# Two transformer layers on one core: first pipeline's mixes, value bias and k rounding rewritten, later sums widened, and loads, statistics and stores moved across the seams between stages

## The chip, the cores and the metric

One core of a Trainium2 chip runs the whole kernel. The metric is device time in microseconds (us) of one execution, as the median of several runs. Engines are named as in the profile: PE is TensorE (matrix products), DVE is VectorE, ACT is ScalarE, POOL is GpSimd, and SP is the queue from which nearly all transfers are issued.

## The reference, cut to what matters

The input x has 8 sequences of 512 tokens and 128 channels. Each of two layers adds attention (16 heads of 8 channels, causal) and a feed-forward part to x, both computed from the layer norm of x.

```python
xn = _layernorm(x)
x = x + L0_attn(xn) + L0_ffn(xn)
xn = _layernorm(x)
x = x + L1_attn(xn) + L1_ffn(xn)

# L0 feed-forward (token shift)
xr = mu_r * xn + (1 - mu_r) * xn_prev
xk = mu_k * xn + (1 - mu_k) * xn_prev
out = sigmoid(xr @ W_r.T) * (square(relu(xk @ W_k.T)) @ W_v.T)
# L0 attention: scores times a gate per head (from the sequence's mean), softmax, @ v, @ wo.T + bo
# L1 attention: gelu of rotated q and k, v from a latent of 32 channels, @ wo + bo
# L1 feed-forward: blockwise FP4 quantization of x, weights and h; silu(gate) * up; down
```

The softmax weights of a query add up to one, so a bias on v comes out of attention unchanged, and then goes through the output weights.

## The kernel before

The kernel is one program of stages. Each stage is a block: every engine has a list of instructions in written order, semaphores order them across engines, and a block ends when all engines have ended their lists. The stages are:

1. `layer0_front` ("front 0"): layer norm, q, k, v, gates and feed-forward of layer 0. It is a pipeline over the 8 sequences. In turn n the PE does `keys(n)`, `values(n)`, `channel(n)`, `receptance(n)`, `transpose_xn(n+1)`, `later_sums(n)`, `queries(n-1)`, `feed(n)`. DVE does `gate_mix(n-1)`, `add_values(n)`, `rest_k(n)`, one part of `quantize_weights` (FP4 weights of layer 1, one part a turn), `mixes(n+1)`, `split_k(n)`, `scale_q(n-1)`. POOL squares relu(k) (`c_ka`), takes the rest of q after rounding (`c_qrest`), adds the feed-forward output to x in two steps (`c_mixb`, then `x`) and makes the third part of q. q and k are kept as three bf16 parts each (`c_qp`, `c_kp`), which SP stores to memory (`q_img`, `k_img`).
2. `attention` of layer 0 ("attention 0"): 32 quads of four heads. An "a" pass computes the scores for the row maxima (PE into `a_ring`, DVE reduces into `a_nmax`), a "b" pass computes them again with the maxima subtracted (`a_nrows`), ACT takes exp (`a_probs`), POOL masks, PE multiplies by v (`a_ps_o`). The first 12 units of the "a" pass come ahead of everything. SP loads quad q+4 in quad q; the first four quads are loaded at the block's start. POOL's `split_max` makes three bf16 parts of each quad's maxima with eight instructions. `add_x` adds a sequence's output to x.
3. `layer_norm_stats`: 32 `bn_stats`, one for each tile of 128 tokens, then the square root and `rstd`, `shift`.
4. `layer1_front` ("front 1"): layer 1's pipeline over 8 sequences, with the tables `rot`, `wkv`, `bkv`, `wv` loaded at its start; every engine but POOL waits for them (`w_in`). DVE's `add_values` ends a turn; PE's `latent` of the next turn waits for it (`v_ready`).
5. `attention` of layer 1 ("attention 1"), then a block of its own in which SP stores x to `out` with 8 transfers.

The order is written by hand everywhere. The mixes of front 0 are:

```python
line.step(nc.vector.tensor_scalar(kept_k[:, :], now, colb[:, 3:4], None, ALU.mult))
line.step(nc.vector.tensor_scalar(kept_r[:, :], now, colb[:, 2:3], None, ALU.mult))
line.settle()
nc.vector.scalar_tensor_tensor(xk[:, :], before, omm[:, 1:2], kept_k[:, :], ALU.mult, ALU.add).then_inc(s["mixed"], 1)
nc.vector.scalar_tensor_tensor(xr[:, :], before, omm[:, 0:1], kept_r[:, :], ALU.mult, ALU.add).then_inc(s["mixed"], 1)
```

## Time and profile before

| | |
|---|---|
| median of 3 runs | 899.92 us (899.12 to 903.66) |
| profiled execution, its own time | 900.55 us |
| span of its trace | 898.5 us, granted PE clock 0.894 of full speed |
| busy: PE, DVE, ACT, POOL | 720.4, 708.2, 533.7, 464.9 us |
| span of attention 0 and attention 1 | 262.4 and about 261 us |

The span is measured from the first to the last instruction. A busy share is an average over stages with different limits, so the rows further down are taken stage by stage. A row of the timeline gives start, duration, engine, line, operation and operands, and in brackets how long the engine sat idle before it and who ended that.

### The profile page before, as it was taken

The page shows a single profiled execution, that of the slowest core. Times are in us where ns is not written, and L with a number is a line of the kernel's source. Part 1 is how long each engine was busy: PE and PEld are TensorE (multiplying, and loading weights), DVE is VectorE, ACT ScalarE, POOL GpSimd, SP SyncE. Part 2 cuts the span into 40 slices and gives each one's busy share as a digit, 9 for nine tenths or more (in the row PEclk, how much of TensorE's full clock was granted, in tenths as well). Part 3 has the DMA queues.
Part 4 walks back from the last instruction along what each step waited for, and adds up shares of the span by engine and source line. Part 5 has one row for each costly group of instructions (what it writes and reads, how often), then busy time and mean ns, then how long its engine had stood idle before and what let it go on. Part 6 is the DMA issues. An engine that isn't in the chain of part 4 may idle for free. (4 is left out here: it accounts for less than half of the span.)

```text
span 898.5 us, 23651 instructions
## 1 busy us (share of the span) xinstructions
PE 720.4 (80%) x9473; PEld 384.4 (43%) x9473; DVE 708.2 (79%) x1027; ACT 533.7 (59%) x806; POOL 464.9 (52%) x1195
## 2 busy tenths in 40 slices
PE   3796824999999999965777887764799999999994
PEld 2585611344444444432344444444244444444442
DVE  5679926898999999834799999983888888888861
ACT  2565420777777777844455555551377777777782
POOL 2235662676667666731344444441376656665671
PEclk9999965799999999986889888886589999999996
DMA  6023352122121222000021111112222111111103
GB/s 187 36 100 113 115 185 87 57 57 57 57 57 56 57 57 57 21 2 25 1 87 56 69 70 71 70 71 101 60 57 56 56 57 56 57 57 55 53 10 93
DMA packets 62652, 59.50 MB, mean 66 GB/s; under 512 B 10160, under 2 KB 57808, under 8 KB 62544
## 3 DMA queue, kind: packets, MB, share of 16 engines
q1 hardware_dynamic: 61680, 56.95, 20.0%
q8 instruction: 75, 1.23, 0.6%
q10 hardware_dynamic: 864, 1.05, 0.5%
q14 instruction: 33, 0.27, 0.1%
HBM read 29.92 MB, written 27.26 MB: 64 GB/s over the span
## 5 line engine op out<-in xcount | busy, mean ns | idle before, releaser
L937 DVE TENSOR_REDUCE a_nmax<-a_ring 128x2 f32<-128x1024 f32 (+3 forms) x448 | 393.3, 910 | 50.9 <-PE a_ring L820 45.4
L1016 ACT ACTIVATE a_probs<-a_ring 128x1024 f32<-128x1024 f32 x320 | 325.9, 1022 | 104.2 <-PE a_ring L837 101.3
L1111 POOL TENSOR_SCALAR_AFFINE_SELECT a_probs<-a_probs 128x256 f32<-128x256 f32 (+1 forms) x448 | 190.8, 440 | 128.2 <-ACT a_probs L1016 127.4
L853 PE MATMUL a_ps_o<-a_probs,a_vh 128*25 128x256 f32 (+2 forms) x2560 | 189.4, 388 | 0.0
L808 PE MATMUL a_ring<-kh,qm 48*64 48x512 bf16 (+3 forms) x2048 | 136.3, 322 | 42.6 <-DMA qm<-q_img 20.7
L837 PE MATMUL a_ring<-qm,kh 51*64 51x512 bf16 (+3 forms) x2048 | 135.0, 319 | 7.8 <-DMA qm<-a_nrows 6.3
L837 PEld LDWEIGHTS a_ring<-qm,kh 51*64 51x64 bf16 x2048 | 42.8, 105 | 110.0 <-issue 66.6
L808 PEld LDWEIGHTS a_ring<-kh,qm 48*64 48x64 bf16 x2048 | 53.1, 110 | 82.7 <-ACT a_probs L1016 30.7
L820 PE MATMUL a_ring<-amask,identb 64*64 64x128 bf16 (+2 forms) x1280 | 86.8, 240 | 0.0
L853 PEld LDWEIGHTS a_ps_o<-a_probs,a_vh 128*25 128x25 f32 x2560 | 53.9, 102 | 59.0 <-POOL a_probs L1111 17.6
L1412 ACT ACTIVATE f_act_g<-f_ps_g 128x352 f32<-128x352 f32 x32 | 14.9, 465 | 53.8 <-PE f_ps_u L1291 53.8
L1081 POOL TENSOR_TENSOR a_nparts<-a_nmax,ones 128x8 bf16<-128x8 f32 x128 | 23.3, 204 | 44.0 <-DVE a_nmax L951 26.2
L820 PEld LDWEIGHTS a_ring<-amask,identb 64*64 64x64 bf16 x1280 | 40.3, 114 | 10.9 <-issue 0.5
L692 POOL TENSOR_TENSOR c_ka<-c_kr 128x512 f32<-128x512 f32 x8 | 8.4, 1052 | 66.9 <-ACT c_kr L431 66.9
L1024 ACT ACTIVATE a_nrows<-a_ps_w 48x128 bf16<-48x128 bf16 x64 | 16.8, 262 | 41.6 <-PE a_ps_w L865 40.0
L1573 POOL TENSOR_TENSOR f_kc<-f_kc,f_ks 128x512 f32<-128x512 f32 x8 | 19.3, 2413 | 42.2 <-DVE f_ks L1483 42.2
L1275 PE MATMUL f_ps_r<-f_xt,w 128*128 128x512 f32 x64 | 41.0, 775 | 0.0
L1195 POOL TENSOR_TENSOR f_xy<-f_xy,f_xsc 128x512 f32<-128x512 f32 x8 | 11.1, 1391 | 57.2 <-DVE f_xy L1476 57.2
L1290 PE MATMUL f_ps_g<-f_wg,f_xqt 128*128 128x352 f32 x64 | 27.0, 504 | 13.7 <-DVE f_h L1502 13.5
L1299 PE MATMUL f_ps_h<-ident,f_hy 128*128 128x128 f32 (+1 forms) x96 | 20.6, 335 | 21.5 <-ACT f_ht L1420 11.4
L987 DVE TENSOR_TENSOR x<-x,a_ring 128x512 f32<-128x512 f32 x16 | 11.0, 687 | 29.0 <-PE a_ring L889 29.0
L1419 ACT ACTIVATE f_ht<-f_ps_h 128x256 f32<-128x256 f32 x32 | 12.2, 382 | 33.8 <-PE f_ps_h L1299 33.6
(226 smaller groups left out, 1232.4 us busy)
## 6 DMA issues: line engine op xcount, KB each, us to landing
kh<-k_img SPq DMA_DIRECT2D x128, 96.0 KB, 2.2
qm<-q_img SPq DMA_DIRECT2D x128, 96.0 KB, 2.2
k_img<-c_kp SPq DMA_DIRECT2D x8, 384.0 KB, 2.3
q_img<-c_qp SPq DMA_DIRECT2D x8, 384.0 KB, 3.0
q_img<-f_qp SPq DMA_DIRECT2D x8, 384.0 KB, 2.5
k_img<-f_kp SPq DMA_DIRECT2D x8, 384.0 KB, 2.3
x<-in_x SPq DMA_DIRECT2D x8, 256.0 KB, 7.8
k_img<-c_kp SPq DMA_DIRECT2D x8, 256.0 KB, 2.6
```

The costliest lines, as they stand in the source:

```text
L808: nc.tensor.matmul(ps[64 * half:64 * half + 64, r, at:at + (i + 1) * P], qm[rows, im, ab, i * P + 64 * half:i * P + 64 * half + 64], kh[ro ...
L820: last = nc.tensor.matmul(out, identb[rows, rows], mask, start=False, stop=True, skip_group_check=True)
L837: last = nc.tensor.matmul(ps[64 * half:64 * half + 64, r, at:at + T - j * P], kh[rows, im, ab, j * P + 64 * half:j * P + 64 * half + 64], ...
L853: last = nc.tensor.matmul(ps_o[32 * k:32 * k + OW + VW, c0:c1], vh[:, j, 8 * (m // 2 % 2) + 2 * k + m % 2, :], probs[:, m % 2, v, r, c0 + ...
L937: nc.vector.tensor_reduce(out, ins, AX.X, ALU.max, negate=True).then_inc(s["a_reduced"], 1)
L1016: nc.scalar.activation(probs[:, m % 2, v, :, :].rearrange("p r t -> p (r t)"), ring[:, SLOT["b", g], :, :].rearrange("p r t -> p (r t)"), ...
L1081: line.step(nc.gpsimd.tensor_tensor(part(0)[:, r], nm[:, r], one[:, r], ALU.mult))
L1111: nc.gpsimd.affine_select(diagonal, diagonal, [[0, diagonal.shape[1]], [1, P]], ALU.is_ge, 0.0, base=0, channel_multiplier=-1).then_inc(s[ ...
L1275: nc.tensor.matmul(ps_r[k % 2][:, :], w1[:, k, :], xt[:, :], start=True, stop=True).then_inc(s["r_mm"], 1)
L1290: nc.tensor.matmul(ps_g[:, 0:INNER], xqt[:, t * P:t * P + P], wg[:, 0:INNER], start=True, stop=True)
L1299: done = nc.tensor.transpose(ps_h[0:w, k * P:k * P + P], hy[:, m % 2, t * INNER + at:t * INNER + at + w], ident[:, :])
L1573: nc.gpsimd.tensor_tensor(kc[:, :], kc[:, :], ks[:, :], ALU.add).then_inc(s["k_sum"], 1)
```

## The change

- Front 0, mixes: `moved = now - before` once, then xk and xr are each `moved * mu + before`: three DVE instructions in place of four.
- Value bias: v is copied from PSUM without its bias, by ACT (`copy_values`), in both fronts. The bias goes once through the output weights (`project_bias` on DVE, `project_biases` on PE, `add_projected` on DVE) and is added to the row bias `rowb`. That row is added to x by POOL's `add_bias` in both attentions; so POOL's `c_mixb` goes from front 0.
- k: ACT rounds k with its bias straight from PSUM; the copy `kf` goes, and DVE's `rest_k` reads PSUM.
- The square of relu(k) moves from POOL to ACT.
- Later sums: ten 128-column products of a turn become one of 512 columns, one of 256 and one of 128. For them POOL adds tiles of v (`c_vsum`, two adds of 128 columns a turn).
- `split_max`: four POOL instructions of 16 elements in place of eight of 8; `nmax` has another layout.
- Seams: the first four quads of each attention are loaded by SP at the end of the front ahead of it (`load_quad`, `PRELOADED`); the tables of layer 1 are loaded in front 0; the `bn_stats` run inside attention 0 (`tile_stats`, `LATE_STATS`); x is stored by sequence inside attention 1 (`store_out`).

The last two pieces below are SP's and DVE's in `layer1_front`, the others `layer0_front`'s and `attention`'s.

```diff
-                    line.step(nc.vector.tensor_scalar(kept_k[:, :], now, colb[:, 3:4], None, ALU.mult))
-                    line.step(nc.vector.tensor_scalar(kept_r[:, :], now, colb[:, 2:3], None, ALU.mult))
-                    line.settle()
-                    nc.vector.scalar_tensor_tensor(xk[:, :], before, omm[:, 1:2], kept_k[:, :], ALU.mult, ALU.add).then_inc(s["mixed"], 1)
-                    nc.vector.scalar_tensor_tensor(xr[:, :], before, omm[:, 0:1], kept_r[:, :], ALU.mult, ALU.add).then_inc(s["mixed"], 1)
...
+                    line.step(nc.vector.tensor_tensor(moved[:, :], now, before, ALU.subtract))
+                    line.settle()
+                    nc.vector.scalar_tensor_tensor(xk[:, :], moved[:, :], colb[:, 3:4], before, ALU.mult, ALU.add).then_inc(s["mixed"], 1)
+                    nc.vector.scalar_tensor_tensor(xr[:, :], moved[:, :], colb[:, 2:3], before, ALU.mult, ALU.add).then_inc(s["mixed"], 1)
...
-                    nc.vector.tensor_tensor(krest[:, :], kf[:, :], kp[:, m % 2, 0, :], ALU.subtract).then_inc(s["k_rest"], 1)
+                    nc.vector.scalar_tensor_tensor(krest[:, :], ps_k[:, :], colb[:, 1:2], kp[:, m % 2, 0, :], ALU.add, ALU.subtract).then_inc(s["k_rest"], 1)
...
+                def copy_values(m):
+                    act.wait_ge(s["v_mm"], m + 1)
+                    nc.scalar.activation(v_all[:, m, :], ps_v[:, :], ACT.Identity).then_inc(s["v_ready"], 1)
...
+                def square(m):
...
+                    nc.scalar.activation(ka[:, :], kr[:, :], ACT.Square).then_inc(s["ka_ready"], 1)
...
-                        nc.gpsimd.tensor_tensor(ka[:, :], kr[:, :], kr[:, :], ALU.mult).then_inc(s["ka_ready"], 1)
+                        nc.gpsimd.tensor_tensor(vsum[:, n % 2, 1, :], v_all[:, n, 2 * D:3 * D], v_all[:, n, 3 * D:4 * D], ALU.add).then_inc(s["v_summed"], 1)
+                        pool.wait_ge(s["v_summed"], 2 * n + 1)
+                        nc.gpsimd.tensor_tensor(vsum[:, n % 2, 0, :], vsum[:, n % 2, 1, :], v_all[:, n, D:2 * D], ALU.add).then_inc(s["v_summed"], 1)
...
+                    if n == NB:
+                        sp.wait_ge(s["consts"], 1)
+                        sp.wait_ge(k_stored[2], STORED)
+                        sp.wait_ge(q_stored[2], STORED)
+                        for m in range(PRELOADED):
+                            load_quad(sp, m, q_img, k_img, qm, kh, qk_in)
...
+LATE_STATS = {(QUADS - 2, 1): 0, (QUADS - 2, 2): 1, (QUADS - 1, 0): 2, (QUADS - 1, 1): 3, (QUADS, 0): 4, (QUADS, 1): 5,
+              (QUADS, 4): 6, (QUADS + 2, 4): 7}
...
+                def store_out(n):
+                    sp.wait_ge(s["x_added"], base["x_added"] + n + 1)
+                    sp.dma_start(out[n].rearrange("(t p) d -> p t d", p=P), x[:, TT * n:TT * n + TT, :]).then_inc(stored, 16)
...
+                    if m == NB - 1:
+                        for i in range(PRELOADED):
+                            load_quad(sp, i, q_img, k_img, qm, kh, qk_in)
...
-                        add_values(n + 1)
```

On POOL, one steady turn of front 0 stands in these rows before (the first names what is written, behind the arrow what is read):

```order
L692 TENSOR_TENSOR c_ka<-c_kr 128x512
L696 TENSOR_TENSOR c_qrest<-c_qf,c_qp 128x512
L703 TENSOR_TENSOR c_mixb<-c_mix,rowb 128x512
L706 TENSOR_TENSOR x<-x,c_mixb 128x512
L710 TENSOR_TENSOR c_qp<-c_qrest,c_qp 128x512
```

and in these now:

```order
L731 TENSOR_TENSOR c_vsum<-v_all 128x128
L733 TENSOR_TENSOR c_vsum<-c_vsum,v_all 128x128
L737 TENSOR_TENSOR c_qrest<-c_qf,c_qp 128x512
L742 TENSOR_TENSOR x<-x,c_mix 128x512
L746 TENSOR_TENSOR c_qp<-c_qrest,c_qp 128x512
```

Two instructions of 512 columns are gone and two of 128 columns stand at the turn's start; the other three keep their order.

On DVE, front 0 from `gate_mix(1)` to the mixes' end (turn 2, whose part of `quantize_weights` is the three small rows) reads before:

```order
L563 TENSOR_TENSOR c_mix<-c_ps_f,c_r 128x512
L539 TENSOR_TENSOR v_all<-c_ps_v,rowb 128x512
L546 TENSOR_TENSOR c_krest<-c_kf,c_kp 128x512
L617 TENSOR_SCALAR wsc<-c_wam 128x70
L619 RECIPROCAL c_wam<-wsc 128x70
L621 TENSOR_SCALAR c_wam<-c_wam 128x70
L531 TENSOR_SCALAR c_kept_k<-c_xt,colb 128x512
L532 TENSOR_SCALAR c_kept_r<-c_xt,colb 128x512
L534 SCALAR_TENSOR_TENSOR c_xk<-c_xt,c_omm,c_kept_k 128x512
L535 SCALAR_TENSOR_TENSOR c_xr<-c_xt,c_omm,c_kept_r 128x512
```

and now:

```order
L602 TENSOR_TENSOR c_mix<-c_ps_f,c_r 128x512
L585 SCALAR_TENSOR_TENSOR c_krest<-c_ps_k,colb,c_kp 128x512
L656 TENSOR_SCALAR wsc<-c_wam 128x70
L658 RECIPROCAL c_wam<-wsc 128x70
L660 TENSOR_SCALAR c_wam<-c_wam 128x70
L566 TENSOR_TENSOR c_moved<-c_xt 128x512
L568 SCALAR_TENSOR_TENSOR c_xk<-c_moved,colb,c_xt 128x512
```

The addition of the value bias is gone, the rest of k reads PSUM, and one subtraction stands where two scalings stood.

On SP, the end of front 0 and the start of attention 0 (each `kh`/`qm` row is two transfers of one quad) read now:

```order
L163 DMA k_img<-c_kp 128x512
L156 DMA q_img<-c_qp 128x3x512
L156 DMA q_img<-c_qp 128x2x512
L156 DMA q_img<-c_qp 128x512
L171 DMA kh<-k_img 48x2x512 x2
L171 DMA qm<-q_img 48x2x512 x2
L171 DMA kh<-k_img 48x2x512 x2
L171 DMA qm<-q_img 48x2x512 x2
L171 DMA kh<-k_img 48x2x512 x2
L171 DMA qm<-q_img 48x2x512 x2
L171 DMA kh<-k_img 48x2x512 x2
L171 DMA qm<-q_img 48x2x512 x2
```

and behind them the last two sequences' q stores, three transfers each, then the block's end. Before, these 16 loads were the first of the attention's block; now they are ahead of the last six q stores in the same queue.

Of the kernel before, what the change touches and what calls it, by code (L numbers as in the profile page):

```python
# [68 lines left out]
def build(nc, a, out):  # L69
# [8 lines left out]
    with ctx:  # L78
# [11 lines left out]
        colb = sb("colb", [P, 8])  # L90
# [7 lines left out]
        shift = sb("shift", [P, NB * TT])  # L98
        qk_in = [sem(f"qk_in{i}") for i in range(IMAGES)]
# [5 lines left out]

        layer0_front(nc, sem, a, x, ones, ident, tri, identb, amask, kh, rowb, colb, w0, w1, nlater, gpos, wy, wsc,
                     v_all, later, q_img, k_img)
        attention(nc, sem, 0, x, qm, kh, ident, identb, amask, w0[:, 3, :], gpos, nlater, v_all, later,
                  q_img, k_img, ones, qk_in, rowb, signals)
        layer_norm_stats(nc, sem, x, rstd, shift)  # L110
        layer1_front(nc, sem, a, x, rstd, shift, ident, rowb, colb, w1, wy, v_all, q_img, k_img)
        attention(nc, sem, 1, x, qm, kh, ident, identb, amask, w1[:, 4, :], gpos, nlater, v_all, later,
                  q_img, k_img, ones, qk_in, rowb, signals)


        with nc.Block() as blk:
            @blk.sync
            def _(sp):
                stored = sem("stored")
                for b in range(NB):  # L120
                    sp.dma_start(out[b].rearrange("(t p) d -> p t d", p=P),
                                 x[:, TT * b:TT * b + TT, :]).then_inc(stored, 16)
                sp.wait_ge(stored, NB * 16)


def layer_norm_stats(nc, sem, x, rstd, shift):

    with ExitStack() as c:
        half = c.enter_context(nc.sbuf_tensor("e_half", [P, NB * TT, 6], F32))
        msum, diff, var, root = [c.enter_context(nc.sbuf_tensor("e_" + k, [P, NB * TT], F32)) for k in ("msum", "diff", "var", "root")]  # L130
        stats, step, var_ready, sqrt_ready = sem("e_stats"), sem("e_step"), sem("e_var_ready"), sem("e_sqrt_ready")
        with nc.Block() as blk:
            @blk.vector
            def _(dve):
                line = Line(dve, step)
                for i in range(NB * TT):
                    nc.vector.bn_stats(half[:, i, :], x[:, i, :]).then_inc(stats, 1)
# [36 lines left out]

STORED = 16 * 3

# [4 lines left out]
def layer0_front(nc, sem, a, x, ones, ident, tri, identb, amask, kh, rowb, colb, w0, w1, nlater, gpos, wy, wsc,  # L181
                 v_all, later, q_img, k_img):
# [4 lines left out]
    with ExitStack() as c:  # L187
# [3 lines left out]
        def bank(name):  # L191
            return c.enter_context(nc.psum_tensor("c_" + name, [P, 512], F32))

        half = sb("half", [P, NB * TT, 6])
# [19 lines left out]
        mix, mixb = sb("mix", [P, T]), sb("mixb", [P, T])  # L214
# [6 lines left out]
                 "xn_ready xn_read xt_ready mixed q_mm k_mm v_mm r_mm c_mm f_mm l_mm q_ready k_ready v_ready "  # L221
                 "r_ready kr_ready ka_ready l_read mix_ready mix_read q_round k_round q_rest k_rest k_split q_split "
                 "x_done").split()
        s = {k: sem("c_" + k) for k in names}
        q_stored, k_stored = [[sem(f"c_{k}_stored{e}") for e in range(2)] for k in "qk"]
        x_in = [sem(f"c_x_in{b}") for b in range(NB)]
        with nc.Block() as blk:
            @blk.sync
            def _(sp):
# [21 lines left out]

            @blk.tensor
            def _(pe):
# [36 lines left out]

                def transpose_xn(m):
# [7 lines left out]
                def keys(m):  # L299
                    pe.wait_ge(s["xt_ready"], m + 1)  # L300
                    if m > 0:
                        pe.wait_ge(s["k_ready"], m)
# [29 lines left out]
                def later_sums(m):  # L332
                    pe.wait_ge(s["v_ready"], m + 1)
                    if m > 0:
                        pe.wait_ge(s["l_read"], m)
                    for i in range(TT):
                        for j in range(i, TT):
                            done = nc.tensor.matmul(ps_l[:, i * P:i * P + P], tri[:, 1, :] if i == j else ones[:, :],
                                                    v_all[:, m, j * D:j * D + D], start=(j == i), stop=(j == TT - 1))
                    done.then_inc(s["l_mm"], 1)  # L340
# [11 lines left out]
                for n in range(NB + 1):  # L352
                    if n < NB:
# [6 lines left out]
                        channel(n)  # L360
                        if n == 1:
# [17 lines left out]
            def _(act):  # L379
# [21 lines left out]
                def bias_k(m):  # L401
                    act.wait_ge(s["k_mm"], m + 1)
                    if m > 0:
                        act.wait_ge(s["k_rest"], m)
                    nc.scalar.activation(kf[:, :], ps_k[:, :], ACT.Identity, bias=colb[:, 1:2]).then_inc(s["k_ready"], 1)

                def round_k(m):
                    act.wait_ge(s["k_ready"], m + 1)
                    if m > 1:
                        act.wait_ge(k_stored[m % 2], m // 2 * STORED)  # L410
                    nc.scalar.activation(kp[:, m % 2, 0, :], kf[:, :], ACT.Identity).then_inc(s["k_round"], 1)
# [15 lines left out]
                def relu(m):  # L427
# [3 lines left out]
                    nc.scalar.activation(kr[:, :], ps_c[:, :], ACT.Relu).then_inc(s["kr_ready"], 1)  # L431

# [1205 lines left out]
```

## Rows read from the trace of the kernel before

**Rows 1.** Windows of the two attentions: busy us (instructions) by engine, PE clock, DMA.

```profile
137.05:399.44 262.39, 237.66 (x4160) 111.33 (x4160) 220.31 (x313) 182.22 (x249) 165.68 (x579) 0.94 0.18 52
628.32:889.09 260.77, 236.40 (x4160) 111.62 (x4160) 210.96 (x264) 181.71 (x217) 156.75 (x520) 0.94 0.17 50
```

**Rows 2.** Timeline of one steady turn of front 0, 99.5 to 111.6.

```profile
99.57 0.67 DVE L563 TENSOR_TENSOR c_mix<-c_ps_f,c_r 128x512 f32<-128x512 f32 x1
...
101.58 0.69 DVE L546 TENSOR_TENSOR c_krest<-c_kf,c_kp 128x512 f32<-128x512 f32 x1 [0.74 <-ACT c_kp L411]
...
102.11 1.06 POOL L692 TENSOR_TENSOR c_ka<-c_kr 128x512 f32<-128x512 f32 x1 [4.33 <-ACT c_kr L431]
102.19 2.16 DVE L633 TENSOR_TENSOR wy<-wy,c_wp 128x1120 f32<-128x1120 f32 x1
102.41 0.60 ACT L399 ACTIVATE c_xt<-c_ps_t 128x512 f32<-128x512 f32 x1
...
103.13 2.24 POOL L696 TENSOR_TENSOR c_qrest<-c_qf,c_qp 128x512 f32<-128x512 f32 x1
...
104.28 1.38 DVE L531 TENSOR_SCALAR c_kept_k<-c_xt,colb 128x512 f32<-128x512 f32 x1
...
105.33 1.46 POOL L703 TENSOR_TENSOR c_mixb<-c_mix,rowb 128x512 f32<-128x512 f32 x1
...
106.86 1.33 POOL L706 TENSOR_TENSOR x<-x,c_mixb 128x512 f32<-128x512 f32 x1
107.11 1.64 DVE L534 SCALAR_TENSOR_TENSOR c_xk<-c_xt,c_omm,c_kept_k 128x512 f32<-128x512 f32 x1
...
108.15 1.60 POOL L710 TENSOR_TENSOR c_qp<-c_qrest,c_qp 128x512 bf16<-128x512 f32 x1
108.67 1.64 DVE L535 SCALAR_TENSOR_TENSOR c_xr<-c_xt,c_omm,c_kept_r 128x512 f32<-128x512 f32 x1
...
111.55 0.67 DVE L563 TENSOR_TENSOR c_mix<-c_ps_f,c_r 128x512 f32<-128x512 f32 x1
```

**Rows 3.** All eight `gate_mix` of front 0: duration min/median/max ns, first and last start.

```profile
L563 DVE TENSOR_TENSOR c_mix<-c_ps_f,c_r x8: 672/674/692, 36.2 to 122.3; 128x512 f32<-128x512 f32 x8
```

**Rows 4.** Timeline of the seam between front 0 and attention 0.

```profile
121.51 12.61 SPq L165 DMA_DIRECT2D q_img<-c_qp  x9
...
137.05 0.81 SPq L1150 DMA_DIRECT2D kh<-k_img  x2
...
140.64 0.64 PE L808 MATMUL a_ring<-kh,qm 48*64 48x512 bf16 x4 [16.11 <-DMA qm<-q_img]
```

**Rows 5.** Timeline of the seam between attention 0 and front 1.

```profile
399.75 6.28 DVE L137 BATCH_NORM_STATS2 e_half<-x 128x6 f32<-128x128 f32 x32 [0.32 <-PEq L777]
...
408.23 0.37 SPq L1236 DMA_DIRECT2D f_rot<-in_rot  x1
...
412.89 1.65 ACT L1354 ACTIVATE f_xn<-x,shift,rstd 128x128 f32<-128x128 f32 x4 [5.56 <-DMA f_wv<-in_wv]
```

**Rows 6.** Timeline of a steady turn of front 1, 502.4 to 520.6.

```profile
502.61 2.59 POOL L1195 TENSOR_TENSOR f_hy<-f_hy,f_hsc 128x1408 f32<-128x1408 f32 x1 [1.56 <-DVE f_hy L1498]
...
503.28 1.89 PE L1269 MATMUL f_ps_lv<-f_xt,f_wkv 128*32 128x512 f32 x2 [1.42 <-DVE v_all L1506]
...
504.79 0.45 DVE L1175 TENSOR_SCALAR f_xsc<-f_xam 128x32 f32<-128x32 f32 x1
...
509.02 1.44 POOL L1195 TENSOR_TENSOR f_xy<-f_xy,f_xsc 128x512 f32<-128x512 f32 x1 [3.82 <-DVE f_xy L1476]
...
511.20 0.60 PE L1262 MATMUL f_ps_t<-ident,f_xy 128*128 128x128 f32 x4
...
520.57 0.52 DVE L1502 TENSOR_TENSOR f_h<-f_act_g,f_ps_u 128x352 f32<-128x352 f32 x1 [1.33 <-ACT f_act_g L1412]
```

**Rows 7.** Timeline: start of attention 1 and the stores at the end.

```profile
624.74 0.81 SPq L1150 DMA_DIRECT2D kh<-k_img  x2
...
628.32 0.64 PE L808 MATMUL a_ring<-kh,qm 48*64 48x512 bf16 x4 [4.59 <-DMA qm<-q_img]
...
889.37 5.99 SPq L121 DMA_DIRECT2D out<-x  x8
```

**Rows 8.** DMA issues: KB each, us from issue to landing.

```profile
out<-x SPq DMA_DIRECT2D x8, 256.0 KB, 3.6
```

More of the change, by code:

```diff
@@ L172, in store_k, with load_quad, stored_by, stored_count @@
         sp.dma_start(slots[:, at:at + many, :], parts[:, 0:many, :]).then_inc(stored, 16)
-STORED = 16 * 3
+def load_quad(sp, m, q_img, k_img, qm, kh, qk_in):
+    im, n, h = m % IMAGES, m // 4, 2 * (m % 4)
+    for img, dst in ((k_img, kh), (q_img, qm)):
+        for r in range(2):
+            sp.dma_start(dst[64 * r:64 * r + QKR, im, :, :],
+                         img[n][8 * r + h:8 * r + h + 2].rearrange("a r t -> r a t")).then_inc(qk_in[im], 16)
+STORED = 16 * 3
+PRELOADED = 4
+LAT = 32
+def stored_by(n):
+    return 2 if n == 0 else n % 2
+def stored_count(n):
+    return 0 if n == 0 else (n - 1) // 2 * STORED
 GROUPS = ((0, 2), (2, 6), (6, 8))
 def layer0_front(nc, sem, a, x, ones, ident, tri, identb, amask, kh, rowb, colb, w0, w1, nlater, gpos, wy, wsc,
-                 v_all, later, q_img, k_img):
+                 v_all, later, q_img, k_img, qm, qk_in, half, rot, wkv, bkv, wv):
     DH = D // 2
@@ L335, in later_sums @@
                         pe.wait_ge(s["l_read"], m)
[L336 to L340, printed above, removed]
+                    nc.tensor.matmul(ps_l[:, :], tri[:, 1, :], v_all[:, m, :], start=True, stop=False, skip_group_check=True)
+                    pe.wait_ge(s["v_summed"], 2 * m + 2)
+                    nc.tensor.matmul(ps_l[:, 0:2 * P], ones[:, :], vsum[:, m % 2, 0:2, :].rearrange("p i d -> p (i d)"), start=False, stop=False,
+                                     skip_group_check=True)
+                    nc.tensor.matmul(ps_l[:, 2 * P:3 * P], ones[:, :], v_all[:, m, 3 * P:4 * P], start=False, stop=True,
+                                     skip_group_check=True).then_inc(s["l_mm"], 1)
                 def feed(m):
@@ L470, in _ @@
                             root_var(2)
+                        copy_values(n)
                         if n == 1:
@@ L474, in _ @@
                         sigmoid(n)
+                        square(n)
                         if n + 1 < NB:
@@ L655, in _ @@
                 variance(2)
-                add_values(0)
                 scale_shift(2)
@@ L747, with attention @@
            "outt_ready": OCTETS, "outt_read": OCTETS, "post_step": OCTETS, "share_ready": 2 * OCTETS, "w_read": OCTETS,
-           "outputs_ready": OCTETS, "heads_read": NB, "headst_ready": NB, "wo_done": NB, "x_added": NB, "bias_added": 0}
-def attention(nc, sem, layer, x, qm, kh, ident, identb, amask, wo, gpos, nlater, v_all, later, q_img, k_img, ones, qk_in, rowb, s):
+           "outputs_ready": OCTETS, "heads_read": NB, "headst_ready": NB, "wo_done": NB, "x_added": NB, "bias_added": NB}
+def attention(nc, sem, layer, x, qm, kh, ident, identb, amask, wo, gpos, nlater, v_all, later, q_img, k_img, ones, qk_in, rowb, s,
+              half, stats, out):
     L = f"a{layer}_"
@@ L1156, in place_max @@
                                      nrows[24 * r:24 * r + 24, :]).then_inc(s["nrows_in"], 16)
-                for m in range(4):
-                    load_qk(m)
                 place_max(0)
@@ L1412, in silu, with copy_values @@
                     nc.scalar.activation(act_g[:, t % 2, :], ps_g[:, 0:INNER], ACT.Silu).then_inc(s["silu_ready"], 1)
+                def copy_values(m):
+                    act.wait_ge(s["v_mm"], m + 1)
+                    nc.scalar.activation(v_all[:, m, :], ps_lv[:, :], ACT.Identity).then_inc(s["v_ready"], 1)
                 def copy_h(m, t):
@@ L1457, in _ @@
                         silu(n + 1, 2)
+                        copy_values(n + 1)
                         if n + 2 < NB:
```

217 lines of the change are left out of this document (105 added, 112 removed).

## Prediction, before the changed kernel was run

> **What bounds the kernel now.** I read the page's slices first (to find the stages), then windows of each stage, then the timeline of one steady turn of each front and of each seam. They give four kinds of time.
>
> The two attentions take 262.4 and 260.8 us, 58% of the 898.5 (the first window begins with the block, the second with PE's first product), and PE is busy 237.7 and 236.4 of them [rows 1]. DVE follows with 220 and 211, POOL with 166 and 157. PE work sets them, and the change removes none of it.
>
> Front 0 goes in turns of 11.98 us, from one `gate_mix` (99.57) to the next (111.55) [rows 2]. DVE has no gap but the 0.74 ahead of `c_krest`, so it bounds the turn. But look at how long its instructions last. POOL's `c_qrest` ends at 105.37, and `c_kept_k`, begun at 104.28, ends 0.29 later; POOL's `x` ends at 108.19, and `c_xk`, begun at 107.11, ends 0.56 later; `c_qp` ends at 109.75 and `c_xr` 0.56 later. It goes the other way too: `wy` ends at 104.35, and `c_qrest`, begun at 103.13, then needs 1.02 more. So the two engines take turns. An instruction's duration there is the other engine's remaining work plus its own 0.3 (scaling), 0.6 (two-source) or 1.1 to 1.2 (POOL). Work taken from POOL is therefore work taken from DVE's path.
>
> Front 1 goes in turns of about 24 us. DVE is the busiest engine, but PE stands still 1.42 us for `add_values` at the turn's start, and DVE stands still 1.33 us for PE's and ACT's chain at 520.57 [rows 6].
>
> The seams: PE's first product of attention 0 comes 3.59 us after the block's start (137.05 to 140.64) [rows 4]; from the start of the statistics to front 1's first normalization pass 13.14 us [rows 5]; attention 1 repeats the 3.58 us, and the stores begin at 889.37 and end at 898.5 [rows 7].
>
> **Front 0, a turn.** I replay the turn of [rows 2] with the new lists, setting `gate_mix` to zero.
> - ACT: rounding k straight from PSUM saves one pass, so the rounded k is there 0.63 earlier and `c_krest` can start at 1.38 (it was 2.01). `copy_values` and the square add about 0.5 each between rounding and `c_xt`, which was written at 2.84 to 3.44: now to about 3.8. ACT has 14 instructions in a turn; at the 0.60 of `c_xt` that is at most 8.4 us, so it does not bound.
> - DVE: `c_krest` to 2.05, `wy` behind it.
> - POOL: the two `c_vsum` are not in the trace. The nearest row is `c_ka`, 1.06 for 512 columns [rows 2]; 128 columns cost between a quarter of it and all of it, and I take 0.35 as near the quarter plus a start. First sum 1.95 to 2.3, `wy` 2.3 to 3.5, second sum to 3.8, `c_qrest` to 4.95, `c_moved` (two-source, 0.6) to 5.55, `x` to 6.7, `c_xk` to 7.3, third part of q to 8.4, `c_xr` to 9.0. What follows `c_xr` is unchanged: from its end (110.31) to the next `gate_mix` (111.55) 1.24 [rows 2].
>
> That makes 10.2 against 11.98: 1.8 less a turn. From the first to the last `gate_mix` there are seven turns in 86.1 us [rows 3], the first with the gates' softmax and the last without mixes; both lose something like it (POOL has nothing left to take turns with in the first), so 7 x 1.8 = 12.6. Bounds: if the engines hardly met, only the removed instructions of DVE (the wait's 0.63, and 2.1: the 2.83 from `c_kept_k`'s start to `c_xk`'s against some 0.7 for one subtraction) would count: 2.7 a turn, 19; if a sum cost POOL the whole 1.06, 0.5 a turn, 3.5.
>
> Here a rule can be weighed. By the Trainium skill, SBUF — State Buffer, "Two separate sides", DVE and POOL share a port pair as an exclusive lock, taken by DVE's instructions with two SBUF inputs or in a 2-port mode. By it `c_moved`, `c_xk` and `c_xr` still queue with POOL, which gives the 10.2; adding up DVE's own changes with the old durations would give 9.3 a turn and 6 us more gain in all. The trace agrees with the rule.
>
> The wide later sums take some 0.7 us of PE in a turn away, and the bias products add four passes once. PE waits in every turn for `c_xr`, so both cost nothing; were that cover gone, 0.7 a turn would be gained. The tables add four transfers to SP's queue ahead of the first k store, which waits for a whole first turn. The waits that SP now has ahead of the preloads are for sequence 0's stores, six turns old.
>
> **Seam to attention 0.** The drain after the last turn loses `c_mixb` (1.3). But on SP 16 loads stand ahead of the last six q stores; two take 0.81, so they hold the queue for 6.5 us or a little more. The q stores of the last three sequences occupied it from 121.51 to 134.12, nine issues that mostly waited for their data [rows 4]; the loads fill that wait, and the last six then go out back to back, 1 to 2 us late. I set this against the 1.3: zero. PE then starts at once instead of after 3.59: 3.5 gained. Front 0 and seam: **16.1**.
>
> **Attentions.** `split_max` halves on POOL, whose masks PE does not wait for; `add_bias` comes to attention 0, 8 times. Attention 1 has it already: from its first product it takes 260.8, and attention 0 from its own (140.64 to 399.44) 258.8 [rows 1, 4], though attention 0 has more to do. I take half of these 2 us as the price, **1.0**, with bounds of 3 gained and 5 lost (8 times 0.6 of DVE waiting its turn). The statistics of sequences 0 to 6 lie where DVE has run out of reductions: hidden; if not, they would cost 5.5.
>
> **Seam to front 1.** From the last `add_x` to front 1's first normalization it was 13.46 (13.14 and the block's 0.32). Of the 32 statistics 4 remain in it, 0.87 with their start. Then come the block's 0.32, the 2.2 from the statistics' end (406.03) to the next block (408.23), and 0.3 since the statistics no longer cover the square root's table load; the 4.66 of waiting for tables go. That is 3.7 in place of 13.46. PE's nine weight transposes now stand in front of the first transpose of x, some 0.5 us. Gained: **9.3** (8 to 10) [rows 5].
>
> **Front 1.** `add_values` (0.68) leaves DVE, but what gains? POOL's `f_hy` runs to 505.20, and DVE's `f_xsc`, begun at 504.79, ends at 505.24: it waited its turn. Coming 0.6 earlier it would wait 0.6 longer. What gains is PE: its latent starts 1.4 earlier. POOL's `f_xy` ends at 510.46 and PE transposed it at 511.20, being busy; that 0.66 moves through gate, silu and the DVE wait of 1.33 at 520.57 [rows 6]. So 0.66 in seven turns and 0.6 in the last: **5.2**. Bounds: 0 (another waiter shows up) and 8 x 1.3 = 10.
>
> **Seam to attention 1.** The preloads start after sequence 6's stores, a turn before they are needed: 3.58 go, **3.4**.
>
> **End.** The seventh store goes out in the tail, the eighth at about 889.1: issue 0.5 and landing 2.6 to 3.6 [rows 8] end at 892.4, against 898.5: **6.1**. By the Trainium skill, DMA: Bandwidth & Descriptors, "Anatomy of one DMA", 2 us plus bytes over 436 GB/s give 2.6 for 256 KB, which would make it 6.5.
>
> **Sum.** 16.1 + 9.3 + 5.2 + 3.4 + 6.1 - 1.0 = 39.1. The span becomes 859.4, and with the 2.05 us around it (900.55 - 898.5) the time 861.4. The profiled execution lay 0.6 above the median of the runs (899.92), so the median should be **861**.
>
> **Rivals.** A change of this kernel below 0.5% (4.5 us) can't be told from none.
> 1. The forecast, 60%; its own range is 852 to 870, from the bounds of the fronts (-6 to +8) and of attention.
> 2. The engines stop meeting. `c_xt` arrives before POOL takes `c_qrest`, and a turn goes to ACT's 8.4 us: 3.6 x 7 = 25 instead of 12.6, and front 1 gives 1.3 a turn, 5 more: 861 - 17 = 844; half of it 852. The many free microseconds of POOL speak for it, the strict alternation in [rows 2] against. 14%.
> 3. The fronts don't follow. POOL's chain of sum, rest, sum becomes the turn's bound, or the 16 loads hold the last stores back by their whole 7.3: half of front 0's gain and all of front 1's go, 8 + 5.2 = 13: 874; either alone 866 to 869. 17%.
> 4. Attention pays. `add_bias` and the statistics delay DVE at the ring, 4 + 5.5: 870. 6%.
> 5. Slower than before. The new layout makes `split_max` dear: POOL becomes attention's bound. A quad takes 262/32 = 8.2 us with POOL busy 5.2 of them [rows 1]. To lose the 39 gained elsewhere it must add 0.6 us to each of 64 quads beyond the 3.0 that are free, 3.6 in four instructions, 0.9 each: from there it decides. Eight such instructions and seven masks share POOL's 5.2 now, which speaks against. At 1.0 each the time would be 861 + 64 x 1.0 = 925. 2%. As much again, 1%, for no change to within 0.5%.
>
> The range that leaves out no more than 2 in 10 is 849 to 873. Faster by over 0.5%: 0.96, within: 0.01, slower: 0.03.
>
> **What would show it.** Front 0: `gate_mix` to `gate_mix` 10.2 us, DVE instructions still ending 0.3 to 0.6 behind POOL's. PE's first product of attention 0 within 1 us of the block's start, near 125. From that product attention 0 takes 260, attention 1 261. From the last `add_x` to front 1's first normalization 3.7. Front 1's turn 23.3. The last store issued 0.3 after the last `add_x`, its landing the end. The forecast is wrong if a front's turn is bound by another engine than DVE with POOL, or if the attention's quads change.

## The result, and the profile after

The changed kernel takes 874.83 us (median of 4 runs, 874.33 to 875.39) where the kernel before took 901.31 in the same session (4 runs, 899.12 to 903.66): a ratio of 0.970, with a 95% interval of 0.968 to 0.973. It is faster by 26.5 us. I had forecast 861 with a range of 849 to 873, so the gain was a third smaller than forecast and the time lies just above the range. The profiled execution has a span of 873.7 us, 24.8 below the 898.5 of before.

The first step is to find the stage where the forecast fails. Read the boundaries off both traces and subtract:

| stage | before, us | after, us | gained | forecast |
|---|---|---|---|---|
| front 0 and seam, to PE's first product of attention 0 | 140.64 | 125.57 | 15.1 | 16.1 |
| attention 0, to the end of the last `add_x` | 258.80 | 258.34 | 0.5 | -1.0 |
| seam to front 1's first normalization | 13.45 | 3.63 | 9.8 | 9.3 |
| front 1, to the end of its last `add_down` | 211.57 | 222.64 | **-11.1** | **5.2** |
| seam to PE's first product of attention 1 | 3.86 | 0.32 | 3.5 | 3.4 |
| attention 1 | 260.77 | 260.45 | 0.3 | 0 |
| end, behind the last `add_x` | 9.4 | 2.8 | 6.7 | 6.1 |

Six of the seven rows hold to within 1.5 us. Front 1 has one instruction more on ACT in a turn and one less on DVE, and takes 11 us longer.

**Front 0.** All eight `gate_mix`, which answer [rows 3], and a steady turn, which answers [rows 2] (timeline: start, duration, engine, line, operation, and the idle time before it):

```profile
L602 DVE TENSOR_TENSOR c_mix<-c_ps_f,c_r x8: 674/676/692, 36.0 to 107.6; 128x512 f32<-128x512 f32 x8
```

```profile
89.12 0.68 DVE L602 TENSOR_TENSOR c_mix<-c_ps_f,c_r 128x512 f32<-128x512 f32 x1
...
91.14 1.51 DVE L672 TENSOR_TENSOR wy<-wy,c_wp 128x1120 f32<-128x1120 f32 x1
...
91.54 1.42 POOL L733 TENSOR_TENSOR c_vsum<-c_vsum,v_all 128x128 f32<-128x128 f32 x1
...
92.92 1.15 POOL L737 TENSOR_TENSOR c_qrest<-c_qf,c_qp 128x512 f32<-128x512 f32 x1
92.93 1.69 DVE L566 TENSOR_TENSOR c_moved<-c_xt 128x512 f32<-128x512 f32 x1 [0.29 <-ACT c_xt L429]
...
94.03 1.72 POOL L742 TENSOR_TENSOR x<-x,c_mix 128x512 f32<-128x512 f32 x1
...
94.66 1.65 DVE L568 SCALAR_TENSOR_TENSOR c_xk<-c_moved,colb,c_xt 128x512 f32<-128x512 f32 x1
```

The turn is 10.00 us (89.12 to 99.12); the replay had said 10.2. The engines still take turns: the second sum, of 128 columns, ends 0.31 behind `wy`; `c_moved` ends 0.55 behind `c_qrest`, `c_xk` 0.56 behind `x`.

**Seams.** SP and PE at the seam to attention 0, which answers [rows 4], then the seam to front 1 [rows 5], then attention 1's start and the end [rows 7]:

```profile
110.68 1.06 SPq L171 DMA_DIRECT2D kh<-k_img  x2
...
117.51 1.18 SPq L171 DMA_DIRECT2D qm<-q_img  x2
118.74 4.08 SPq L156 DMA_DIRECT2D q_img<-c_qp  x6
...
125.57 0.64 PE L849 MATMUL a_ring<-kh,qm 48*64 48x512 bf16 x4 [16.70 <-PEq L238]
...
383.94 0.87 DVE L1033 BATCH_NORM_STATS2 half<-x 128x6 f32<-128x128 f32 x4
...
387.54 1.65 ACT L1400 ACTIVATE f_xn<-x,shift,rstd 128x128 f32<-128x128 f32 x4 [0.91 <-PEq L125]
...
609.49 0.69 DVE L1565 TENSOR_TENSOR x<-x,f_ps_d 128x512 f32<-128x512 f32 x1 [9.76 <-PE f_ps_d L1354]
610.50 0.41 PE L849 MATMUL a_ring<-kh,qm 48*64 48x512 bf16 x4 [1.05 <-PEq L1278]
...
870.98 0.38 SPq L1193 DMA_DIRECT2D out<-x  x1
```

PE no longer waits for loads at either attention, 4 statistics are left of 32, and one store of 8 is left behind the last `add_x`. What is not nothing is SP's 8 us of loads, from 110.68 on, ahead of the last six q stores.

**The attentions**, windows as in [rows 1]: PE's work is what it was, POOL's fell by 8 and by 15 us (fewer, larger instructions in `split_max`), and the spans did not follow.

```profile
125.57:383.91 258.34, 237.91 (x4160) 110.73 (x4160) 224.55 (x341) 182.41 (x249) 157.50 (x459) 0.94 0.17 47
610.50:870.95 260.45, 234.85 (x4160) 110.89 (x4160) 211.52 (x265) 181.52 (x217) 141.59 (x395) 0.95 0.19 53
```

**Front 1**, where the time went. Here is PE in a steady turn, which answers [rows 6]:

```profile
504.46 1.04 PE L1316 MATMUL f_ps_lv<-f_xt,wkv 128*32 128x512 f32 x2
505.44 1.98 PE L1322 MATMUL f_ps_r<-f_xt,w 128*128 128x512 f32 x4
507.92 0.55 PE L1346 MATMUL f_ps_h<-ident,f_hy 128*128 128x128 f32 x3 [0.50 <-POOL f_hy L1242]
509.58 0.55 PE L1346 MATMUL f_ps_h<-ident,f_hy 128*128 128x128 f32 x3 [1.10 <-ACT f_ht L1470]
...
513.18 1.12 PE L1309 MATMUL f_ps_t<-ident,f_xy 128*128 128x128 f32 x4 [2.39 <-POOL f_xy L1242]
514.09 3.62 PE L1322 MATMUL f_ps_r<-f_xt,w 128*128 128x512 f32 x4
517.51 1.38 PE L1337 MATMUL f_ps_g<-f_wg,f_xqt 128*128 128x352 f32 x2
```

and before the same instructions, with the last wait of the turn, behind which the next latent and its 1.42 [rows 6] follow:

```profile
505.09 3.78 PE L1275 MATMUL f_ps_r<-f_xt,w 128*128 128x512 f32 x4
...
511.64 1.88 PE L1275 MATMUL f_ps_r<-f_xt,w 128*128 128x512 f32 x4
513.36 0.76 PE L1290 MATMUL f_ps_g<-f_wg,f_xqt 128*128 128x352 f32 x2
...
524.42 0.86 PE L1290 MATMUL f_ps_g<-f_wg,f_xqt 128*128 128x352 f32 x2 [1.39 <-DVE f_h L1502]
```

Compare the durations of equal instructions. The four passes of `f_ps_r` took 3.78 at the turn's start and 1.88 behind the transposes before; now it is 1.98 and 3.62. The granted clock says the same (windows: length, busy us of PE, PEld, DVE, ACT, POOL, then the clock as a share of 2.4 GHz). Before:

```profile
503.30:508.70 5.40, 5.40 (x7) 1.57 (x8) 5.12 (x11) 3.23 (x6) 1.90 (x1) 0.50 0.00 0
...
511.20:514.60 3.40, 3.40 (x15) 1.97 (x14) 3.26 (x5) 1.96 (x3) 1.61 (x2) 1.00 0.02 5
```

and after:

```profile
504.50:507.40 2.90, 2.90 (x7) 0.78 (x6) 2.87 (x5) 2.80 (x4) 2.12 (x1) 1.00 0.00 0
...
510.80:513.20 2.40, 0.02 (x1) 0.02 (x1) 2.37 (x5) 0.00 (x0) 1.51 (x2) 0.74 0.00 0
513.20:518.90 5.70, 5.70 (x11) 3.14 (x12) 4.83 (x6) 1.88 (x2) 2.27 (x2) 0.51 0.00 0
```

Before, PE stood still 1.39 and then 1.42 us, did the latent and the first rotated products at half clock (1.2 GHz), where nobody was waiting for them, and came to the transposes of `f_xy` without a gap and at 2.4 GHz. Now the latent starts early and at full clock, as I had forecast, so PE has done its work early, stands still 0.50, 1.10 and 2.39 us, and the clock falls in that last gap, just before the transposes, on which the turn hangs. From their start to the first gate product it is 4.33 us (513.18 to 517.51) where it was 2.16 (511.20 to 513.36). The turns on either side of this one have the same gaps, but their clock rises again sooner, and there it is 3.8 us. A turn that took 24 us takes 25 or 26 now.

### The profile page after: what moved, and what is told of

The parts are those of the page before. It is cut to its first block and busy times, and to the rows that moved or that the text cites. A ratio compares the mean times of both kernels' runs of the same rounds, so it can differ in the third digit from the quotient of the medians.

```text
span 873.7 us, 23179 instructions
## 1 busy us (share of the span) xinstructions
PE 713.4 (82%) x9365; PEld 371.7 (43%) x9365; DVE 691.1 (79%) x1006; ACT 538.6 (62%) x822; POOL 432.1 (49%) x947
## 5 line engine op out<-in xcount | busy, mean ns | idle before, releaser
L1337 PE MATMUL f_ps_g<-f_wg,f_xqt 128*128 128x352 f32 x64 | 29.5, 547 | 13.8 <-DVE f_h L1552 13.7
L1552 DVE TENSOR_TENSOR f_h<-f_act_g,f_ps_u 128x352 f32<-128x352 f32 x32 | 16.5, 517 | 28.0 <-ACT f_act_g L1458 27.9
L1242 POOL TENSOR_TENSOR f_xy<-f_xy,f_xsc 128x512 f32<-128x512 f32 x8 | 11.1, 1391 | 46.8 <-DVE f_xy L1526 46.8
L731 POOL TENSOR_TENSOR c_vsum<-v_all 128x128 f32<-128x128 f32 x8 | 3.7, 459 | 61.6 <-ACT v_all L433 61.6
L1127 POOL TENSOR_TENSOR a_nparts<-a_nmax,ones 128x16 bf16<-128x16 f32 x64 | 14.2, 221 | 36.5 <-DVE a_nmax L993 21.9
```

Of the source, the lines that this page charges most:

```text
L1337: nc.tensor.matmul(ps_g[:, 0:INNER], xqt[:, t * P:t * P + P], wg[:, 0:INNER], start=True, stop=True)
```

## The experiments

### Is it the clock in front 1?

The theory says: moving the copy of v from DVE to ACT let PE start early, PE idled later in the turn, and its clock was low where the turn hangs on it. The rivals: SP's new waits and loads, or the path (ACT's extra pass, and `f_xsc`, which now takes 1.04 beside POOL's `f_hy` in place of 0.45). Four kernels, timed together.

**The copy back on DVE**, alone (only the calls are shown; the copy itself multiplies by one):

```diff
-                        copy_values(n + 1)          # ACT, behind the third silu
...
+                        copy_values(n + 1)          # DVE, ahead of gated(n + 1, 3)
                         gated(n + 1, 3)
```

> The changed kernel, but in front 1 DVE copies v out of PSUM again, at the old place ahead of the fourth f_h, with an instruction of the old shape (times one in place of plus the bias, so every value is right). ACT's copy of front 1 goes. Theory C (the clock): from one gelu of q to the next a steady turn of front 1 took 24.0 us before and 25.0 or 26.1 in the changed kernel, because PE's latent starts 1.4 earlier at full clock, ends earlier, and PE then idles 2.39 ahead of the transposes of f_xy and does them and the next products at half clock (1.12, 3.62 and 1.38 us against 0.60, 1.88 and 0.76). Then this kernel has turns of 24.0 again and gives some 10 us: about 865. Theory S (front 1 lost its time to the new waits of SP for each turn's stores): turns stay at 25 to 26, 875.

863.91 us (863.08 to 865.81; ratio 0.959, 0.956 to 0.962). 11 us came back with one instruction more on the busiest engine. All of SP's new waits and loads are still in this kernel, so they are not the cause.

```profile
503.20 3.78 PE L1322 MATMUL f_ps_r<-f_xt,w 128*128 128x512 f32 x4
...
509.26 0.60 PE L1309 MATMUL f_ps_t<-ident,f_xy 128*128 128x128 f32 x4
509.70 1.88 PE L1322 MATMUL f_ps_r<-f_xt,w 128*128 128x512 f32 x4
```

The slow products are back at the turn's start and the quick ones behind the transposes.

**A wait added**, and nothing else:

```diff
                 def latent(m):
                     pe.wait_ge(s["xt_ready"], m + 1)
                     if m > 0:
                         pe.wait_ge(s["v_ready"], m)
+                        pe.wait_ge(s["h_tile"], 4 * m)
```

> The changed kernel with one wait more and nothing else: in front 1 PE's latent of the next turn waits also for the fourth f_h of this turn, so it starts about 0.4 us later than it did in the kernel before and some 1.5 us later than in the changed one. Theory C (the clock): the late start brings the products of the turn's start closer to the transposes of f_xy, the clock is up when these come, the turn is 24.0 or shorter in place of 25 to 26, and an added wait makes the kernel faster by about 10 us: 865. Theory P (what hurts is a longer path over ACT's extra 0.59 us pass and DVE's f_xsc, which takes 1.04 in place of 0.45 beside POOL's f_hy): the added wait can only cost, 875 to 880.

862.73 us (861.44 to 865.32; ratio 0.957, 0.954 to 0.961): 12 us faster than without the wait. The path theory allowed only a loss. The copy is ACT's here as in the changed kernel, so neither ACT's pass nor DVE's missing instruction is to blame.

```profile
499.31 1.88 PE L1317 MATMUL f_ps_lv<-f_xt,wkv 128*32 128x512 f32 x2 [1.25 <-DVE f_h L1553]
501.13 3.78 PE L1323 MATMUL f_ps_r<-f_xt,w 128*128 128x512 f32 x4
...
507.24 0.60 PE L1309 MATMUL f_ps_t<-ident,f_xy 128*128 128x128 f32 x4
```

**Two products without use**, in PE's gap:

```diff
+                    if ahead and behind:
+                        pe.wait_ge(s["xt_ready"], n + 2)
+                        for _ in range(2):
+                            nc.tensor.matmul(ps_t[:, :], ident[:, :], xt[:, :], start=True, stop=True)
                     if ahead:
                         transpose_xq(n + 1)
```

> The changed kernel with two products more in each turn of front 1: of 512 columns, into the bank that the transposes of f_xy fill afterwards, ahead of PE's wait for f_xy; their values are overwritten. PE idles 2.39 us there, and at full clock such a product takes about 0.95, so the two fit in. Theory C (the clock): PE's clock stays up, the transposes, the second pair of rotated products and the first gate take 0.60, 1.88 and 0.76 instead of 1.12, 3.62 and 1.38, 2.9 us less a turn, of which 2 or more reach the turn: 860 to 866. Theory P (the path, not the clock): work without use gives nothing, 875 to 877.

859.74 us (859.33 to 860.33; ratio 0.954, 0.951 to 0.956), the best of the four:

```profile
506.33 1.88 PE L1376 MATMUL f_ps_t<-f_xt,ident 128*128 128x512 f32 x4
508.88 0.66 PE L1309 MATMUL f_ps_t<-ident,f_xy 128*128 128x128 f32 x4 [0.67 <-POOL f_xy L1242]
509.38 1.88 PE L1322 MATMUL f_ps_r<-f_xt,w 128*128 128x512 f32 x4
511.10 0.76 PE L1337 MATMUL f_ps_g<-f_wg,f_xqt 128*128 128x352 f32 x2
```

```profile
508.90:511.80 2.90, 2.90 (x11) 1.73 (x12) 2.83 (x4) 1.88 (x2) 2.28 (x2) 1.00 0.02 6
```

The gap of 2.39 is 0.67 now, and the clock stays at 1.00 through the transposes and the products behind them. The turn is 23.4 us, the last five times (455.28, 478.66 and so on to 572.18). That is the 23.3 I had forecast, with both starts early; but it took work that computes nothing.

**This part of the change alone**, in the kernel before (layer 1's value bias is left out, since this kernel adds it nowhere):

```diff
                         silu(n + 1, 2)
+                        copy_values(n + 1)          # ACT
...
-                        add_values(n + 1)           # DVE
                         gated(n + 1, 3)
```

> The kernel before with one part of the change alone: in front 1 ACT copies v between the third silu and the copy of f_xt, and DVE's add_values goes (the value bias of layer 1 is left out). Theory C (the clock): this alone turns 24.0 us a turn into 25 to 26, seven times: the kernel before becomes about 10 us slower, 911. My prediction's step said the opposite, 0.66 a turn gained, 5 us faster, 895. Theory S (the new SP waits or loads did it): 895 to 900.

911.31 us (910.4 to 913.06) beside 901.25 of the kernel before, a ratio of 1.011 (1.008 to 1.014): 10 us slower. The part that I had put at 5 us gained costs 10 by itself. The last gelu of q comes 175.3 us after the first, as in the changed kernel (175.5) and not as before (165.1):

```profile
L1379 ACT ACTIVATE f_qf<-f_qc x8: 629/630/631, 435.1 to 610.4; 128x512 f32<-128x512 f32 x8
```

### Front 0: what is a turn made of?

These are built on the kernel with the filler products (859.74 us, turns of 10.0 us in front 0) and change nothing else. They were timed in another session than that kernel; the kernel before took 901.25 in its session and 901.68 in theirs.

**Later sums narrow again**: ten products on PE, POOL's two `c_vsum` gone.

```diff
-                        nc.gpsimd.tensor_tensor(vsum[:, n % 2, 1, :], v_all[:, n, 2 * D:3 * D], v_all[:, n, 3 * D:4 * D], ALU.add).then_inc(s["v_summed"], 1)
...
-                        nc.gpsimd.tensor_tensor(vsum[:, n % 2, 0, :], vsum[:, n % 2, 1, :], v_all[:, n, D:2 * D], ALU.add).then_inc(s["v_summed"], 1)
...
+                    for i in range(TT):
+                        for j in range(i, TT):
+                            done = nc.tensor.matmul(ps_l[:, i * P:i * P + P], tri[:, 1, :] if i == j else ones[:, :],
+                                                    v_all[:, m, j * D:j * D + D], start=(j == i), stop=(j == TT - 1))
```

> Built on the kernel with the two filler products (859.7 us), like the next three; only front 0 differs. The ten narrow products for the later sums come back on PE and POOL's two c_vsum go. In the changed kernel's turn of 10.00 us the second sum, 128 columns, lasts 1.42 us (it ends when DVE's wy does) and holds c_qrest behind it until 94.07; DVE's c_moved, begun at 92.93, then lasts 1.69, and the two mixes 1.65 and 1.64, each ending behind a POOL instruction. Theory M (the two engines' meetings set the turn): without the sums POOL is a step ahead all through the turn, c_moved and c_xk are done in 0.7 each, the turn is 8 to 9 us, and the kernel 7 to 14 us faster: 846 to 853. Theory A (the sums are paid by DVE's turns for 0.35 each only): 0.7 a turn, 855. Theory P (PE's ten products, some 0.7 us a turn more, are then in the way): 860 or more.

851.84 us (850.01 to 854.63; ratio 0.946, 0.943 to 0.949), 8 us better. The turn is 8.47 us:

```profile
84.70 1.28 POOL L734 TENSOR_TENSOR x<-x,c_mix 128x512 f32<-128x512 f32 x1
84.79 2.38 DVE L671 TENSOR_TENSOR wy<-wy,c_wp 128x1120 f32<-128x1120 f32 x1
...
87.09 0.68 DVE L565 TENSOR_TENSOR c_moved<-c_xt 128x512 f32<-128x512 f32 x1
87.15 1.64 POOL L738 TENSOR_TENSOR c_qp<-c_qrest,c_qp 128x512 bf16<-128x512 f32 x1 [1.16 <-ACT c_qp L452]
...
87.80 1.53 DVE L567 SCALAR_TENSOR_TENSOR c_xk<-c_moved,colb,c_xt 128x512 f32<-128x512 f32 x1
...
89.25 0.74 DVE L568 SCALAR_TENSOR_TENSOR c_xr<-c_moved,colb,c_xt 128x512 f32<-128x512 f32 x1
```

POOL is a step ahead: `x` is done before DVE comes to the mixes. `c_moved` and `c_xr`, 1.69 and 1.64 us in the changed kernel, take 0.68 and 0.74. What still meets a POOL instruction is `wy` (2.38 for 1.51) and `c_xk`. PE is busy 8.19 us of this turn of 8.47, so PE is now near to setting it. The wide sums, a saving on PE, cost the kernel 8 us by two small additions on POOL.

**The square back on POOL**, behind the two sums:

```diff
-                    nc.scalar.activation(ka[:, :], kr[:, :], ACT.Square).then_inc(s["ka_ready"], 1)
...
+                        nc.gpsimd.tensor_tensor(ka[:, :], kr[:, :], kr[:, :], ALU.mult).then_inc(s["ka_ready"], 1)
```

> Built on the kernel with the filler products (859.7 us). The square of relu(k) goes back from ACT to POOL, behind the two sums. Theory M (POOL's work lies on the turn because the engines take turns): c_ka was 1.06 us on POOL, seven turns, 7 us slower: 867; a little less if c_xt comes 0.5 earlier from ACT. Theory A (POOL has room, 49 us busy in 125): no change, 860, or faster by ACT's 0.5 a turn, 856.

867.65 us (866.01 to 870.12), 8 us slower. A steady turn, from one `gate_mix` (81.34) to the next (92.27), is 10.9 us. POOL goes from one instruction to the next, and most of them take turns with one of DVE's:

```profile
86.59 1.60 POOL L734 TENSOR_TENSOR c_qrest<-c_qf,c_qp 128x512 f32<-128x512 f32 x1
88.15 1.72 POOL L739 TENSOR_TENSOR x<-x,c_mix 128x512 f32<-128x512 f32 x1
```

Moving the square to ACT was worth some 0.9 us a turn.

**Four mixes again**:

```diff
-                    line.step(nc.vector.tensor_tensor(moved[:, :], now, before, ALU.subtract))
+                    line.step(nc.vector.tensor_scalar(kept_k[:, :], now, colb[:, 3:4], None, ALU.mult))
+                    line.step(nc.vector.tensor_scalar(kept_r[:, :], now, colb[:, 2:3], None, ALU.mult))
```

> Built on the kernel with the filler products (859.7 us). The mixes have four instructions again, two scalings and two sums, in place of one subtraction and two sums. By the prediction's replay the scalings cost 0.3 each beside or behind POOL where the subtraction costs 0.6, so the turn is about the same: 860 to 862. By the sum of durations (2.83 from the start of c_kept_k to that of c_xk before, 1.69 plus nothing for c_moved now) it is 1.1 a turn slower: 868.

861.1 us (859.85 to 863.09): one more than with three, which these runs hardly tell from none. The turn is 10.10 us. The instruction saved was hidden in DVE's wait for POOL, as the replay had it; adding up durations would have promised 8.

**Two quads ahead of the last stores**, two behind the block's start:

```diff
-                        for m in range(PRELOADED):
+                        for m in range(2):
                             load_quad(sp, m, q_img, k_img, qm, kh, qk_in)
...
+                if layer == 0:
+                    for m in range(2, PRELOADED):
+                        load_quad(sp, m, q_img, k_img, qm, kh, qk_in)
```

> Built on the kernel with the filler products (859.7 us). At the end of front 0 SP loads two quads, not four, ahead of the last six q stores; the other two are loaded first in attention 0's block. In the changed kernel the 16 loads held SP from 110.68 to 118.7, the third parts of q were ready at 111.91 and 116.80, the last six stores were issued from 118.74 to 122.82 and the block ended at 125.5. Theory Q (the loads were in the way of the stores): 8 loads end at 114.7, the last three stores go out at 116.9 to 119.1 and the block ends at 121.8: 3.7 us faster, 856. Theory L (PE then waits for quads 2 and 3, or the stores' landing is slower for other reasons): 860.

856.85 us (854.59 to 857.47). PE's first product comes at 121.93 in place of 125.32, 3.4 us earlier:

```profile
114.80 3.97 SPq L156 DMA_DIRECT2D q_img<-c_qp  x6
...
121.93 0.64 PE L849 MATMUL a_ring<-kh,qm 48*64 48x512 bf16 x4 [12.94 <-PEq L238]
```

**All three mends together** (filler products, narrow sums, two quads):

> The changed kernel with all three mends: the two filler products in front 1, the narrow later sums in front 0 without POOL's two c_vsum, and two quads instead of four loaded ahead of the last six q stores. If they lie in different places and add up: from the filler kernel (858.6 us of span, 859.7 by its runs) the sums took 10.3 of span and 7.9 by the runs, the loads 2.9 in both, so 845.4 of span, 847 to 849 by the runs. If the shorter drain had lost its room to the loads with the sums gone (its stores then wait for the same transfers), 851.

849.64 us (847.57 to 851.27, 6 runs; ratio 0.944, 0.941 to 0.946), beside 900.22 of before. It beats the changed kernel by 25 us and has the lowest median here, but the kernel with the narrow sums and without the two quads (851.84, another session) can't be told from it.

In the traces PE's first product of attention 0 comes at 114.13, and at 115.70 without the two quads: 1.6 us earlier, not 3.4. The loads paid in full all the same. From the last `gate_mix` to that product 14.3 us go by (99.87 to 114.13) where it was 17.9 (97.84 to 115.70), as before the sums were narrowed (14.2 in place of 18.0). What was lost again lies in front 0's first turn: 13.95 us where it was 12.52, with the same instructions and a granted clock of 0.50 in place of 0.80 from 42 to 46 us. Front 1 is 1.5 us longer too (209.8, 208.3), with a granted clock of 0.80 in place of 0.91 up to its first gelu of q. Why the clock stood lower in this execution is not shown.

## Why the prediction was wrong

**The failed step** is that of front 1: "What gains is PE: its latent starts 1.4 earlier ... that 0.66 moves through gate, silu and the DVE wait". Every start that it names did move as it says: the latent no longer waits, and PE takes `f_xy` 0.05 us after POOL has it, where it was 0.74. But the step priced PE's instructions at the durations that they had before, and a product on PE has two durations here, nearly a factor of two apart. What the runs showed in its place: idling moved from the turn's start, where the low clock cost little (with the clock up all through, the filler kernel's turns are 0.6 shorter than those of before), to the gap ahead of the transposes, where the slow stretch costs 1.6 to 2.2 us in a steady turn. The term came to 11.1 lost in place of 5.2 gained. It was in the rows of before: `f_ps_lv` at 1.89 behind a wait of 1.42 [rows 6] was a product at half clock, and I took it for the length of the work. The copy put back, the wait added, the products without use and the part alone each show it from another side, within 3 us of what was written ahead.

My bounds for this term were 0 and 10 gained. I had excluded a loss without a reason, which the range paid for. Rival 3 ("the fronts don't follow", 17%) reached 874, the time that came, by luck: it had half of front 0's gain go to a chain on POOL or late stores. The stores were late, but front 0 as a whole kept 15.1 of its 16.1, and front 1 lost its time to the clock.

**The size of the same step** was off too. With the clock held up, front 1 goes from its first normalization to the last `add_down` in 209.2 us (387.28 to 596.46 in the filler kernel), 2.4 less than before, not 5.2. The seven turns before took 165.1 together, so 23.6 on average: two of them were short already, and 0.66 was to be had only in the others.

**Front 0** was right in its mechanism: a steady turn of 10.00 against 10.2. From the first to the last `gate_mix` 71.6 us went by instead of 86.1, so 14.5 was gained and not 12.6. The three runs on it bear out the taking of turns: the same instruction takes 0.68 or 1.69 as POOL is idle or not, and 1 us on POOL costs 0.9 in a turn. The Trainium skill's rule of the exclusive lock (SBUF — State Buffer, "Two separate sides") agrees with all of them. Rival 2 ("the engines stop meeting") did not come, but it is what the narrow sums bring: from 10.0 to 8.5 us a turn. I had put the sums at 0.35 each; the first took 0.46 and the second, held up by `wy`, 1.42.

**The seam to attention 0** was too bright by 3.1 us. From the start of the last `gate_mix` to PE's first product it was 18.33 before (122.31 to 140.64) and is 17.96 now (107.61 to 125.57), so 0.4 was gained there and not 3.5. I had the six stores 1 to 2 us late behind 16 loads and set that against `c_mixb`. The loads held SP from 110.68 to 118.7, not 6.5 us, and the last store was issued by 122.82, 4 us later than behind 8 loads (118.77). The trace before had it, where its own 16 loads ran from 137.05 [rows 4] to the end of this row, 7.7 us:

```profile
143.87 0.90 SPq L1150 DMA_DIRECT2D qm<-q_img  x2
```

That the row for front 0 and seam came within 1 us of the forecast is luck: 1.9 more in the turns and 3.1 less in the seam nearly cancel.

**The attentions** paid nothing for `add_bias` and the statistics (0.5 gained, -1.0 forecast). **The seams** to front 1 and to attention 1 and **the end** came within 0.6 us each. The figure that I set beside the end from the Trainium skill (DMA: Bandwidth & Descriptors, "Anatomy of one DMA") stands there for transfers issued from POOL's queue, and these stores are SP's; they landed 2.5 us after their issue at the median, near its 2.6. With 2.6 my own terms give 6.3, not the 6.5 that I wrote.

## What to carry to other kernels

An instruction that starts earlier is a gain only if the engine does not idle more later, at a place that counts. In a chain over PE read the granted clock along the turn, and ask of every edit where it moves the idle time to. Where DVE and POOL take turns, price an instruction by the turn that it adds, not by its columns: two additions of 128 columns on POOL cost more than the PE work that they saved. And a term of which the trace shows only the duration before needs a bound on the side of a loss.

## What the runs showed of the hardware

- PE's clock went from 1.00 to about 0.5 of full speed in a gap of 2.39 us, before which PE had stood still for 0.50 and 1.10; it stayed at 1.00 when 1.73 us of that gap were filled with products. Equal instructions then take 0.60 and 1.12, 1.88 and 3.62, 0.76 and 1.38 us.
- Between PE's two levels the same kernel can go in turns of unequal length: 25.0 and 26.0 to 26.1 us alternate in the middle of the changed kernel's front 1, with the same instructions in each.
- Two loads of 96 KB, issued behind one another, took SP's queue 0.89 to 1.18 us here, and the first two of a block 0.81.
